# Loading order at the start, the chunk-state update on VectorE, and the output-weight scaling spread over steps

### What does this kernel compute?

```python
# block 1 and block 3 (same weights):  x = x + 0.5 * ffn(layernorm(x))
xr = mu_r * x + (1.0 - mu_r) * x_prev          # x_prev: one step back in time
xk = mu_k * x + (1.0 - mu_k) * x_prev
r  = sigmoid(xr @ W_r.T)
k_act = square(relu(xk @ W_k.T))
out = r * (k_act @ W_v.T)

# block 2: x = x + attn(layernorm(x)), 16 heads of 64
q, k, v = x @ Wq.T, x @ Wk.T, x @ Wv.T
a = sigmoid(x @ Wg.T)
def step(h, inp):                               # h: 64 x 64 per head
    h = a_t[..., None] * h + k_t[..., None] * v_t[..., None, :]
    y_t = einsum('bhd,bhde->bhe', q_t, h)
y = layernorm(y, gamma, beta)
out = y @ Wo.T
```

### What was edited?

Loads: the second x (`xbload(1)`) goes between the receptance and the value weights on the GpSimd queue; the mask comes last; the residual copy of the first x starts once the value weights have landed; the bf16 stores of the three weights move from the start to steps 3 to 5, the loads of the attention's weights from steps 1 to 3 to steps 6 to 8 and, for the query weights, from step 6 to 12. The first step becomes a function of its own on each engine: K runs over six banks with the input tile as the outer loop, and the layer-norm of the second x moves from K into R.

State: the identity is gone. `hst` now holds the sum before the second decay; `hp` is formed from it by four `scalar_tensor_tensor` instructions of 128 x 128, each multiplying by the last group's second decay (one value per partition) and this group's first decay (one value per head half); VectorE adds `hp` to the PSUM sum as it writes `hst`. `A1` and `A2` change their layouts and `A2` is kept for a group.

Scaling by gamma: one of the eight instructions in each of the steps 3 to 10.

```diff
+            e.wait_ge(s_w[0]["wvf"], 16)
             for h in range(2):
                 load(0, h)
-            for n in ["wkf", "wr", "wvf"]:
-                e.wait_ge(s_w[0][n], 16)
-                e.dma_start(out=d_ws[n], in_=W[0][n][:]).then_inc(s_wst[n], 16)
             for i in range(A0):
                 ffn(i)
-                if i == 4:
+                if 3 <= i <= 5:
+                    n = ("wkf", "wr", "wvf")[i - 3]
+                    e.dma_start(out=d_ws[n], in_=W[0][n][:]).then_inc(s_wst[n], 16)
+                if i == 10:
                     e.wait_ge(s_wo_sc, 8)
...
             wload("wkf", W[0]["wkf"], s_w[0]["wkf"])
-            e.dma_start(out=mask[:], in_=d_maskf[:, 0:128]).then_inc(s_mask, 16)
-            e.dma_start(out=ident[:], in_=d_maskf[:, 128:256]).then_inc(s_ident, 16)
             wload("wr", W[0]["wr"], s_w[0]["wr"])
+            xbload(1)
             wload("wvf", W[0]["wvf"], s_w[0]["wvf"])
-            xbload(1)
+            e.dma_start(out=mask[:], in_=d_maskf[:, :]).then_inc(s_mask, 16)
             for i in range(A0):
...
                     wload("wo", wo_raw, s_wo_raw)
-                elif i <= 3:
-                    name = ("wk", "wv", "wg")[i - 1]
+                elif 6 <= i <= 8:
+                    name = ("wk", "wv", "wg")[i - 6]
                     wload(name, W[0][name], s_w[0][name])
-                elif i == 6:
+                elif i == 12:
                     e.wait_ge(s_wst["wo"], 16)
...
+            def ffn_first():
+                e.wait_ge(s_w[0]["wkf"], 16)
+                for k in range(NJ):
+                    e.wait_ge(v_xk, k + 1)
+                    for m in range(6):
+                        n = mm(P[m][:, :], col(W[0]["wkf"], k, m), xk[0][:, tile(k)],
+                               start=(k == 0), stop=(k == NJ - 1))
+                        if k == NJ - 1:
+                            n.then_inc(t_k, 1)
+                ffn_k(0, 6)
+                ffn_k(0, 7)
+                for m in range(NJ):
+                    ffn_r(0, m)
+                    if m == 3:
+                        xstats(1)
+                    elif m == 5:
+                        bcast_mean(lx(1))
+                    elif m == 7:
+                        bcast_rstd(lx(1))
+                for m in range(NJ):
+                    ffn_v(0, m)
             def ffn(i):
...
                 i.then_inc(t_yi, 1)
-                e.wait_ge(v_hp, N + 1)
                 e.wait_ge(s_kt[N % 3], 16 * (N // 3 + 1))
...
                         e.wait_ge(v_h, N)
-                    mm(PH[:, :], ident[:], hp[N % 3][:], start=True, stop=False)
                     for b in range(4):
                         i = mm(PH[:, 128 * b:128 * b + 128], kT[N % 3][:, 128 * b:128 * b + 128],
-                               V[:, D * b + 128 * j:D * b + 128 * j + 128], start=False, stop=(b == 3))
+                               V[:, D * b + 128 * j:D * b + 128 * j + 128], start=(b == 0), stop=(b == 3))
                     i.then_inc(t_h, 1)
+                e.wait_ge(v_hp, N + 1)
                 e.wait_ge(t_yi, N + 1)
...
-            e.wait_ge(s_memset, 12)
+            e.wait_ge(s_memset, 13)
             xstats(0)
...
             bcast_rstd(0)
-            for i in range(A0):
+            ffn_first()
+            for i in range(1, A0):
                 ffn(i)
...
             proj("G", 0, "wg", t_g)
-            e.wait_ge(s_ident, 16)
             for N in range(NN):
...
+            def ffn_first():
+                for m in range(NJ):
+                    relu(0, m)
+                for j in range(NJ):
+                    squares(1, j)
+                for m in range(4):
+                    sigmoid(0, m)
+                ln_mean(lx(1))
+                ln_rstd(lx(1))
+                sigmoid(0, 4)
+                sigmoid(0, 5)
+                ln_nm(lx(1), v_app, 4)
+                sigmoid(0, 6)
+                sigmoid(0, 7)
+                ln_rs(lx(1))
+                for j in range(NJ):
+                    squares(2, j)
             def ffn(i):
...
                 e.activation(em[:], la[:], AF.Exp).then_inc(a_eneg, 1)
-                if N >= 2:
-                    e.wait_ge(v_hp, N - 1)
                 if N >= 3:
-                    e.wait_ge(v_h, min(N - 2, NN - NJ))
-                s1_, s2_ = 4 * (N % 2), 8 * (N % 3)
-                e.activation(A1[:, s1_:s1_ + 4], bt(lam[:])[:, :, 63], AF.Exp, scale=-1.0)
-                a2 = A2[:, s2_:s2_ + 8].rearrange("p (b h) -> p b h", h=2)
-                e.activation(a2[0:64, :, 0], bt(la[:])[0:64, :, 127], AF.Exp, scale=-1.0)
-                e.activation(a2[64:128, :, 1], bt(la[:])[64:128, :, 127], AF.Exp, scale=-1.0).then_inc(a_A, 1)
+                    e.wait_ge(v_hp, N - 2)
+                s1_, s2_ = 8 * (N % 3), 4 * (N % (2 * NJ))
+                e.activation(A2[:, s2_:s2_ + 4], bt(la[:])[:, :, 127], AF.Exp, scale=-1.0)
+                a1 = A1[:, s1_:s1_ + 8].rearrange("p (b h) -> p b h", h=2)
+                e.activation(a1[0:64, :, 0], bt(lam[:])[0:64, :, 63], AF.Exp, scale=-1.0)
+                e.activation(a1[64:128, :, 1], bt(lam[:])[64:128, :, 63], AF.Exp, scale=-1.0).then_inc(a_A, 1)
...
             e.copy(betab[:], vecs[:, 24:32]).then_inc(s_betab, 1)
-            e.wait_ge(s_memset, 12)
+            e.wait_ge(s_memset, 13)
             for j in range(NJ):
...
             ln_rs(0)
-            for j in range(NJ):
-                squares(1, j)
-            for i in range(A0):
+            ffn_first()
+            for i in range(1, A0):
                 ffn(i)
...
                     residual(i, p)
+            def ffn_first():
+                for j in range(4):
+                    mix_r(0, j)
+                for m in range(6):
+                    square_k(0, m)
+                for j in range(4, NJ):
+                    mix_r(0, j)
+                square_k(0, 6)
+                square_k(0, 7)
+                var(lx(1))
+                u_carry(1)
+                for p in range(4):
+                    x_centre(1, p)
+                ffn_tail(0)
...
                 square_k(i, 7)
-                if i == 2:
+                if 3 <= i < 3 + NJ:
+                    k = i - 3
                     e.wait_ge(s_wob_mm, 1)
-                    for k in range(NJ):
-                        e.tensor_single_scalar(wo_raw[:, D * k:D * k + D], wo_raw[:, D * k:D * k + D],
-                                               vecs[:, 16 + k:17 + k], ALU.mult).then_inc(s_wo_sc, 1)
+                    e.tensor_single_scalar(wo_raw[:, D * k:D * k + D], wo_raw[:, D * k:D * k + D],
+                                           vecs[:, 16 + k:17 + k], ALU.mult).then_inc(s_wo_sc, 1)
                 ffn_tail(i)
...
                     e.wait_ge(t_y, N - 2)
-                e.tensor_tensor(bt(hp[N % 3][:]), bt(hst[:, tile(j)]),
-                                A1[:, 4 * (N % 2):4 * (N % 2) + 4].unsqueeze(2).to_broadcast([128, 4, CT]),
-                                ALU.mult).then_inc(v_hp, 1)
+                s1_, s2_ = 8 * (N % 3), 4 * ((N + NJ) % (2 * NJ))
+                for b in range(4):
+                    i = e.scalar_tensor_tensor(
+                        hp[N % 3][:, 128 * b:128 * b + 128].rearrange("p (h c) -> p h c", h=2),
+                        hst[:, TW * j + 128 * b:TW * j + 128 * b + 128].rearrange("p (h c) -> p h c", h=2),
+                        A2[:, s2_ + b:s2_ + b + 1],
+                        A1[:, s1_ + 2 * b:s1_ + 2 * b + 2].unsqueeze(2).to_broadcast([128, 2, 64]),
+                        ALU.mult, ALU.mult)
+                i.then_inc(v_hp, 1)
...
                     e.wait_ge(t_h, N + 1)
-                    e.tensor_tensor(hst[:, tile(j)].rearrange("p (r c) -> p r c", c=64),
-                                    PH[:, :].rearrange("p (r c) -> p r c", c=64),
-                                    A2[:, 8 * (N % 3):8 * (N % 3) + 8].unsqueeze(2).to_broadcast([128, 8, 64]),
-                                    ALU.mult).then_inc(v_h, 1)
+                    e.tensor_tensor(hst[:, tile(j)], PH[:, :], hp[N % 3][:], ALU.add).then_inc(v_h, 1)
...
                 u_norm(0, p)
-            for p in range(4):
                 u_diff(0, p)
-            for j in range(NJ):
-                mix_k(0, j)
-            for i in range(A0):
+                mix_k(0, 2 * p)
+                mix_k(0, 2 * p + 1)
+            ffn_first()
+            for i in range(1, A0):
                 ffn(i)
...
             e.memset(hst[:], 0.0).then_inc(v_zero, 1)
-            e.wait_ge(s_memset, 14)
+            e.wait_ge(s_memset, 15)
             scan(0)
```

More of the change, by code:

```diff
@@ L96, in build_program @@
     d_vecs = nc.dram_tensor("vecs", [128, 64], F32, kind="ExternalInput").ap()
-    d_maskf = nc.dram_tensor("maskf", [128, 256], F32, kind="ExternalInput").ap()
+    d_maskf = nc.dram_tensor("maskf", [128, 128], F32, kind="ExternalInput").ap()
     d_o = nc.dram_tensor("o", [NG, NJ, 128, TW], F32, kind="ExternalOutput").ap()
```

(11 more changed lines are left out.)

### Where does the old version spend its time?

The page is one execution under the profiler, slowest core; times in us unless marked ns, Lnnn a source line. Parts: engine busy times, 40 slices in busy tenths (PEclk is TensorE's granted clock), DMA queues, the critical chain, the costliest instruction groups (busy, mean ns, idle before and its releaser), DMA issues.

```text
span 2890.2 us, 53843 instructions; the slowest of 8 cores (2882.7 to 2890.2 us)
## 1 busy us (share of the span) xinstructions
PE 2739.2 (95%) x17496; PEld 1286.3 (45%) x17816; DVE 2035.5 (70%) x3185; ACT 1254.8 (43%) x2496; POOL 219.3 (8%) x366
## 2 busy tenths in 40 slices
PE   1798999999989999999999999999989999999999
PEld 0344444444444444444444444444444444444444
DVE  2567777777667776777677777777776777777775
ACT  1334444444445544445544445544443443443441
POOL 0000000000000111110111110111111000000000
PEclk9999999999999999999999999999999999999999
DMA  9669585565522333313343322333345444444442
GB/s 191 132 121 199 131 161 132 102 132 132 109 66 40 76 85 87 87 52 66 67 87 87 85 61 65 71 75 87 86 115 170 121 132 108 126 132 111 123 132 88
DMA packets 218554, 305.59 MB, mean 106 GB/s; under 512 B 78000, under 2 KB 127152, under 8 KB 217264
## 3 DMA queue, kind: packets, MB, share of 16 engines
q0 software_dynamic: 79776, 134.31, 24.0%
q1 hardware_dynamic: 138512, 167.81, 21.3%
HBM read 243.42 MB, written 109.05 MB: 122 GB/s over the span
## 4 chain that ended last, share of the span: by engine, by line
PE 90%; DVE 3%; DMA 3%; issue 3%; ACT 0%; DVEq 0%; another core or an unknown queue 0%; POOL 0%; ACTq 0%; POOLq 0%; SPq 0%
PE P L396 90%; DMA s_xb<-x 2%; DVE s_st L1035 1%; DVE s_msq L864 1%; DVE s_xk L899 0%; DMA s_kT<-s_k 0%; DVE s_xr L903 0%; DMA x<-s_xa 0%; DVE s_tr L919 0%; DVE s_xres L929 0%; DMA s_xa<-x 0%; ACT s_xsq L680 0%; DVE s_xb L875 0%; DVE s_lam L997 0%
## 5 line engine op out<-in xcount | busy, mean ns | idle before, releaser
L396 PE MATMUL P<-s_xk,s_W_wkf 128*128 128x512 bf16 x1984 | 462.4, 383 | 20.9 <-DVE s_xk L899 7.5
L396 PE MATMUL P<-s_kact,s_W_wvf 128*128 128x512 bf16 x2015 | 449.1, 381 | 10.7 <-DVE s_tr L919 8.8
L396 PE MATMUL P<-s_xr,s_W_wr 128*128 128x512 bf16 x2016 | 445.6, 379 | 1.7
L709 ACT ACTIVATE s_kr<-P 128x512 bf16<-128x512 f32 x256 | 152.3, 595 | 483.9 <-PE P L396 473.0
L919 DVE SCALAR_TENSOR_TENSOR s_tr<-P,s_s 128x512 bf16<-128x512 f32 x256 | 176.4, 692 | 242.7 <-PE P L396 231.9
L396 PEld LDWEIGHTS P<-s_kact,s_W_wvf 128*128 128x128 bf16 x2048 | 201.1, 98 | 253.3 <-issue 14.6
L396 PEld LDWEIGHTS P<-s_xk,s_W_wkf 128*128 128x128 bf16 x2048 | 198.6, 98 | 246.2 <-issue 25.6
L396 PEld LDWEIGHTS P<-s_xr,s_W_wr 128*128 128x128 bf16 x2048 | 200.4, 98 | 241.4
L1035 DVE TENSOR_TENSOR s_st<-P,s_mask 128x512 bf16<-128x512 f32 x256 | 164.9, 686 | 172.8 <-PE P L396 172.8
L997 DVE TENSOR_TENSOR_SCAN s_lam<-s_resetm,s_la 128x512 f32<-128x512 bf16 x128 | 156.6, 1223 | 167.4 <-ACT s_la L770 167.4
L680 ACT ACTIVATE s_xsq<-s_xb 128x512 bf16<-128x512 bf16 x384 | 211.1, 621 | 109.8 <-DMA s_xb<-x 109.8
(11 more groups left out here) (98 smaller groups left out, 3277.6 us busy)
## 6 DMA issues: line engine op xcount, KB each, us to landing
s_xres<-x SPq DMA_DIRECT2D x64, 1024.0 KB, 8.2
s_xb<-x POOLq DMA_DIRECT2D x96, 512.0 KB, 8.6
x<-s_xres SPq DMA_DIRECT2D x32, 1024.0 KB, 7.7
s_xa<-x POOLq DMA_DIRECT2D x128, 256.0 KB, 3.7
x<-s_xa POOLq DMA_DIRECT2D x128, 256.0 KB, 3.8
o<-s_xres SPq DMA_DIRECT2D x32, 1024.0 KB, 5.2
s_W_wkf<-wkf POOLq DMA_DIRECT2D x1, 2048.0 KB, 29.0
s_W_wr<-wr POOLq DMA_DIRECT2D x1, 2048.0 KB, 48.3
```

Of the source, the lines that this page charges most:

```text
L396: return e.matmul(*args, skip_group_check=True, **kw)
L709: e.activation(kr[m % 2][:], P[n % 6][:, :], AF.Relu).then_inc(evF[n % 6], 1)
```

### How long did it take before?

| what | before |
|---|---|
| time, median of 3 runs | 2893.93 us (lowest 2892.67) |
| the profiled execution's own time | 2891.8 us |
| its span, slowest core | 2890.2 us (cores 2882.7 to 2890.2) |
| granted TensorE clock of the cores | 0.994 to 0.995 |

### Faster or slower?

The edit saved 2.7% of the run time.

The changed kernel takes 2813.35 us (median; 2811.86 the lowest), the kernel before on the same chip 2892.67. The ratio is 0.9727, 95% interval 0.9712 to 0.9742: 2.7% faster. Some executions of either kernel ran with a die at a lower clock and are left out of every ratio and comparison here.

The account below looks back on a forecast made before the run. It took TensorE, busy 95% of the span, to bound the kernel nearly everywhere except at the start. The sum was 2893.9 - 57 - 4 - 26 = 2807 us, called 2808, range 2795 to 2832.

Parts of the forecast that it names:

- The start: First step, where TensorE was held by the second x behind three weights: ends near 75 us, 57 us earlier.
- first x 11 us, value weights 54.5: Landing times at the start: first x near 11 us, then weights and second x added up to 54.5 us.
- The allowance of 6 us: End of the first step: 6 us added for cores contending and for late residual and third-x loads.
- bytes in flight on the other queue delay a load: Loads at the start: the second weight, with a weight store beside it, landed only at 53.5 us, the first at 32.3.
- The scalings: Third step, eight weight scalings queued ahead of the gates: spreading them out removes TensorE's 4.0 us wait for a bank.
- The identity product: Attention, 15 of 16 groups, 8 times each: removing it from a TensorE without slack saves 120 x 0.22 = 26 us.
- mostly absorbed: VectorE in attention: four quarter-width scalings replace one of 0.68 us, under 0.3 us more per head pair, mostly hidden.
- a quarter as dear as a full instruction: VectorE's quarter scalings: 2.0 us more in each of 128 pieces, 260 us, some 120 reaching layer-norm; about 2925 us.

### Why was the prediction right, and where its terms were off?

It said 2808 us, range 2795 to 2832; measured were 2813.35 us against 2892.67 before, 2.7% faster. The main cause is the start: TensorE's first value products begin at 59.0 us instead of 117.5, and its second step at 75.3 instead of 131.3 (medians of the cores). These 56.0 us are 71% of the 78.6 us gained along the trace. Before, TensorE waited 41 us for a second x that was queued behind three weights, while stores shared the DMA engines with the last two of these.

**The start: predicted 57 us, measured 56.0.** The prediction added up landing times, first x 11 us, value weights 54.5. The first x came at 13.0 and the value weights at 58, so the loads were 4 us slower than summed; the 14 us of value products took 16, of which 1.8 were a wait for VectorE. The allowance of 6 us covered both. No single piece of the new order carries the gain. Putting one back each time cost, at the first value product: the second x behind the value weights 13.9 us, the stores of two weights at the start 15.3, the residual copy at the start 5.6, the old instruction order in the first step (with the new loads) 15.7. These four add up to 50.6 of 58.5 us. No run put two of them back together, and none the store of the third weight or the place of the mask, so how the parts combine is open. The new instruction order is worth less than that in the end: with the old one the second step started 13.2 us later, but the last value product came only 8.6 us later, since the new order brings the stumble described below.

That bytes in flight on the other queue delay a load was read off rightly by the prediction: a weight landed 21.2 us after the one before it with a store beside it, and 12.6 without; with the stores put back the 21.6 us returned. The Trainium skill, DMA: Bandwidth & Descriptors, section "Queues, rings and completion order", says that each DMA engine takes turns between the queues that have work for it; the three gaps agree.

**The scalings: predicted 4 us, measured about 8, while a cost of 5 was not in the sum.** The term that was mis-sized is "Spread out, they take that away: 4 us". The stretch from the second step to the second block took 659.1 us before and 650.7 with the new loads and scalings and the old first step, in which TensorE was busy for 650.3 of 650.6 us. So the stretch had held 8.4 us, twice the wait that was counted. In the trace of before 8.1 of these are seen: the 4.0 us wait for a bank, a second one of 2.5 us for the variance row, and slow products behind the first, 5.1 us at a granted clock of 0.68, which cost 5.1 x 0.32 = 1.6 us. The windows view (its third number from the end is the granted clock) and the second wait:

```profile
216.80:220.70 3.90, 0.00 (x0) 0.00 (x0) 3.87 (x7) 0.93 (x2) 0.00 (x0) 0.97 1.09 121
220.70:225.80 5.10, 4.81 (x16) 2.03 (x18) 4.68 (x6) 3.45 (x7) 0.00 (x0) 0.68 1.11 166
```

```profile
234.97 0.38 PE L396 MATMUL P<-s_ems,s_selr 128*128 128x256 bf16 x2 [2.52 <-DVE s_msq L864]
```

That all of this is due to the scalings is argued from the place of these waits; no run put them back alone.

The changed kernel takes 655.6 us for the same stretch. The prediction had no term for the 4.9 us between; they are a cost of the new first step. There VectorE normalizes the second x right before the gates of the first step and is busy without a gap from 57.4 to 85.2 us, so the variance row of the third x comes late. In the slowest core TensorE waits 3.44 us for it and then runs 6.4 us at a granted clock of 0.55, which costs 6.4 x 0.45 = 2.9 us more. With the old first step the wait is absent from all eight cores. With the new one and the second x loaded last, the second step starts at 91.0 us instead of 75.3 and the stretch still takes 655.2 us; with the residual copy at the start it takes 656.5. In both, every core waits for the variance row and none for the third x, so neither the early start nor a late load is the main cause. In the changed kernel itself the third x costs 0.2 to 1.9 us besides. Net gain of the stretch: 3.5 us, close to the predicted 4 by two errors that cancel, which is luck.

**The identity product: predicted 26 us, measured 19.** The step "mostly absorbed" missed in one of eight pieces. With the old state update put back the second block took 19.4 us more. Each quarter-width instruction costs VectorE more than a quarter: four take 1.13 us, one of full width took 0.68, so 0.45 us more per piece where under 0.3 was expected. In seven pieces of a group that is hidden; in piece 6, counted from 0, the next group's norm fills VectorE, the key scaling that frees a bank comes late, and the 0.22 us that TensorE saved turn into a loss of 0.12. With one full-width product instead of four quarters this piece saved 0.20 us and the block took 3.9 us less. Of the 26 us, 19 arrived, 14 x 0.34 = 4.8 us went in this piece of the groups 2 to 15, and the other 3 are not located by any run.

The Trainium skill, VectorE: DVE Perf Modes, section "The TRN2 errata — SBUF-src ops pay a fixed extra latency per instruction", says that many small tiles pay a latency per tile that one large tile pays once. The trace agrees: 1.13 us for four of 128 elements against 0.68 us for one of 512, though the four also do one multiplication more per element.

**The third block** was left out of the sum and moved by 0.5 us. The way to a slower kernel, a quarter as dear as a full instruction (2925 us), did not occur: a quarter took 0.345 us, half of a full one, and four of them added 0.45 us per piece, not 2.0. How 260 us of added work were to become 120 of added time was not worked out there from any row.

### What carries over to other kernels?

Where the engine that bounds a kernel waits at the start, write down each load's landing beside the work that the engine could do by then, and order both queues and the first step's instructions by it: here that gave 56 us, and any one piece alone put back cost 7 to 16 at the last value product. Then look at the step behind it: the new order of the first step left VectorE's queue full, and the second step paid 4.9 us of the 13.2 that the order had won. Move stores that nobody needs soon out of the stretch where loads set the pace. When a product is moved from the bounding engine to another one, look at that engine in its fullest piece, not at its average: 74% busy hid the price in seven pieces of eight and not in the one where the norm falls.

### What did the hardware show beyond expectation?

A short wait can be paid twice. After 3.44 us without a product TensorE ran at a granted clock of 0.55 for 6.4 us in the changed kernel, and after 4.0 us it ran at 0.68 for 5.1 us in the kernel before. Around 2.5 us it went either way: after 2.52 us without a product the next 16 took 3.62 us in the kernel before, the pace of its undisturbed steps, and after 2.46 us they took 5.23 us with the second x behind the value weights. The Trainium skill, TensorE: Matmul & The Clock Gate, section "Part 1: The HAM clock gate (the "warmup" mystery)", gives an idle TensorE half its rate; the rows at 0.55 and 0.68, which mix the two levels, agree.

The granted clock of a stretch says nothing where the trace has no clock record. Behind the 41 us wait of the kernel before, the windows view gives 1.00 from 90.0 to 95.4 us, while TensorE's timeline has

```profile
89.85 5.56 PE L396 MATMUL P<-s_xk,s_W_wkf 128*128 128x512 bf16 x15 [0.33 <-issue]
...
229.05 3.40 PE L396 MATMUL P<-s_xk,s_W_wkf 128*128 128x512 bf16 x15 [0.16 <-issue]
```

the same 15 products in 5.56 us there and in 3.40 later on. This core's first clock record begins at 94.2 us, and what lies before it counts as 1.00. The products start every 0.43 us up to that time and every 0.22 us from there on, so record and pace agree where there is a record. In the changed kernel the first record begins at 29.4 us, and its products change from 0.43 to 0.22 us at the same time. At the start of a kernel, the pace of the products tells the rate.
